# Attention row sums: reciprocal and multiplication in four column quarters, one behind each of four probability tiles

**Profile.** The page is one execution under the profiler, slowest core; times in us unless marked ns, Lnnn a source line. Parts: engine busy times, 40 slices in busy tenths (PEclk is TensorE's granted clock), DMA queues, the critical chain, the costliest instruction groups (busy, mean ns, idle before and its releaser), DMA issues. The chain is left out here.

```text
span 2511.8 us, 33435 instructions
## 1 busy us (share of the span) xinstructions
PE 2386.3 (95%) x13256; PEld 1512.5 (60%) x13256; DVE 1904.8 (76%) x2473; ACT 1026.3 (41%) x1443; POOL 149.3 (6%) x112
## 2 busy tenths in 40 slices
PE   5999999999998899999999999999998999989897
PEld 4666666666665444444444444444456888877676
DVE  3778878788888888888888888888874876663566
ACT  3333332333332555555555555555542333323322
POOL 0100100100100300000000000000002000005100
PEclk9999999999999899999999999999999999999898
DMA  3223323323332322223322222232221000042100
GB/s 130 90 107 109 105 105 109 105 105 109 105 108 90 127 85 84 85 75 85 85 85 78 85 84 85 72 87 78 85 67 43 1 1 1 1 139 101 47 1 17
DMA packets 109452, 198.54 MB, mean 79 GB/s; under 512 B 11761, under 2 KB 24049, under 8 KB 109297
## 3 DMA queue, kind: packets, MB, share of 16 engines
q1 hardware_dynamic: 109296, 196.40, 24.0%
HBM read 119.56 MB, written 76.81 MB: 78 GB/s over the span
## 5 line engine op out<-in xcount | busy, mean ns | idle before, releaser
L514 DVE TENSOR_TENSOR sums<-sums,probs 128x1024 f32<-128x1024 f32 x496 | 610.5, 1231 | 165.4 <-ACT probs L553 157.4
L305 DVE TENSOR_REDUCE maxima<-sc 128x2 f32<-128x1024 f32 x512 | 603.1, 1220 | 161.0 <-PE sc L372 161.0
L553 ACT ACTIVATE probs<-sc 128x1024 f32<-128x1024 f32 x512 | 512.5, 1022 | 459.2 <-PE sc L581 459.1
L593 PE MATMUL po<-probs,v 128*64 128x512 f32 x2048 | 496.7, 606 | 0.0
L578 PE MATMUL sc<-q,k_hi 64*128 64x512 f32 x2048 | 433.6, 420 | 18.8 <-DVE k_lo L488 18.8
L578 PEld LDWEIGHTS sc<-q,k_hi 64*128 64x128 f32 x2048 | 193.4, 185 | 259.8 <-issue 97.4
L346 PE MATMUL work<-ctxT,wk 128*128 128x512 f32 x1152 | 301.0, 406 | 8.2 <-POOL ctxT L295 8.2
L357 PE MATMUL work<-wv,ctxT 128*128 128x512 f32 x1152 | 300.2, 405 | 0.0
L593 PEld LDWEIGHTS po<-probs,v 128*64 128x64 f32 x2048 | 124.5, 136 | 242.9 <-issue 168.9
L346 PEld LDWEIGHTS work<-ctxT,wk 128*128 128x128 f32 x1152 | 207.5, 189 | 94.2 <-issue 46.2
L357 PEld LDWEIGHTS work<-wv,ctxT 128*128 128x128 f32 x1152 | 207.3, 189 | 85.8 <-issue 46.5
(11 more groups left out here) (234 smaller groups left out, 2307.8 us busy)
## 6 DMA issues: line engine op xcount, KB each, us to landing
keys<-k_out SPq DMA_DIRECT2D x128, 256.0 KB, 2.0
values<-v_out SPq DMA_DIRECT2D x32, 1024.0 KB, 4.3
k_raw<-keys SPq DMA_DIRECT2D x128, 256.0 KB, 2.8
v<-values SPq DMA_DIRECT2D x128, 256.0 KB, 2.6
ctx_raw<-in_ctx SPq DMA_DIRECT2D x16, 768.0 KB, 4.8
w_raw<-in_L_attn_w SPq DMA_DIRECT2D x8, 1024.0 KB, 14.3
w_chunk<-in_L_ffn_w_gate SPq DMA_DIRECT2D x16, 176.0 KB, 2.7
quantised_gate<-w_chunk SPq DMA_DIRECT2D x16, 176.0 KB, 1.8
```

Source lines behind the costliest of these rows:

```text
L305: dve.tensor_reduce(t.maxima[:, j, qt, :, g], sc[:, m % 2], AX.X, ALU.max).then_inc(sc_free, 1)
L514: dve.tensor_tensor(s, s, probs[:, i % PS], ALU.add).then_inc(sum_dve, 1)
L553: act.activation(probs[:, i % PS], sc[:, i % 2], ACT.Exp, scale=SCALE).then_inc(p_done, 1)
L593: mm = pe.matmul(po[heads_of(h), g % 2, :], v[:, pair % VS, kt, heads_of(h)], probs[:, i % PS, h, :], start=(n == 0), stop=(n == PER - 1))
```

**Starting point.**

| what | value |
|---|---|
| time, median of 3 runs | 2513.21 us (2512.03 to 2516.26) |
| profiled execution: its time / its span | 2513.55 us / 2511.8 us |
| PE busy over the span | 2386.3 us (95%) |
| DVE busy over the span | 1904.8 us (76%) |
| ACT busy over the span | 1026.3 us (41%) |
| two passes of PE in a row, their starts | 1099.93 and 1103.86 us |
| 24 us in the middle of a group (1040 to 1064): PE / DVE busy | 24.00 / 20.01 us |
| first and last start of the normalising reciprocal | 974.1 and 1863.2 us |

**Task.**

```python
q = (x @ Wq).reshape(b, n, h, d).transpose(0, 2, 1, 3)
k = (context @ Wk).reshape(b, -1, h, d).transpose(0, 2, 1, 3)
v = (context @ Wv).reshape(b, -1, h, d).transpose(0, 2, 1, 3)
sim = jnp.einsum('bhid,bhjd->bhij', q, k) * scale
attn = jax.nn.softmax(sim, axis=-1)
out = jnp.einsum('bhij,bhjd->bhid', attn, v)
out = out.transpose(0, 2, 1, 3).reshape(b, n, h * d)
return out @ Wo + bo
```

**Change tried.**

`normalise` works on one quarter of the columns, 128 of 512, and is called four times: behind the tiles n = 8, 9, 10 and 11 of the next group, or four times in a row for the last group. The semaphore counts that others wait for become four per group. ScalarE's copy goes from n = 10 to n = 13, VectorE's `outputs_lo` from n = 12 to n = 16.

```diff
-            def normalise(g):
+            def normalise(g, qt):
+                c = slice(qt * P, (qt + 1) * P)
                 dve.wait_ge(l_full, g + 1)
-                dve.reciprocal(l_inv[:], pl[:]).then_inc(l_done, 1)
-                dve.wait_ge(l_done, g + 1)
-                if g:
+                dve.reciprocal(l_inv[:, c], pl[:, c]).then_inc(l_done, 1)
+                dve.wait_ge(l_done, g * TT + qt + 1)
+                if g and qt == 0:
                     dve.wait_ge(on_lo, g)
-                dve.tensor_tensor(on[:], po[:, g % 2], l_inv[:], ALU.mult).then_inc(on_done, 1)
+                dve.tensor_tensor(on[:, c], po[:, g % 2, c], l_inv[:, c], ALU.mult).then_inc(on_done, 1)
...
-                if g and n == 8:
-                    normalise(g - 1)
-                if g and n == 12:
+                if g and 8 <= n < 8 + TT:
+                    normalise(g - 1, n - 8)
+                if g and n == 16:
                     outputs_lo(g - 1)
...
-            normalise(G - 1)
+            for qt in range(TT):
+                normalise(G - 1, qt)
...
-                act.wait_ge(on_done, g + 1)
+                act.wait_ge(on_done, (g + 1) * TT)
...
-                if g and n == 10:
+                if g and n == 13:
                     outputs_hi(g - 1)
...
-                    pe.wait_ge(on_done, g - 1)
+                    pe.wait_ge(on_done, (g - 1) * TT)
...
-                    pe.wait_ge(l_done, g)
+                    pe.wait_ge(l_done, g * TT)
```

**Predicted.** TensorE was taken to bound the weighting stage, waiting for VectorE's normalisation in one hole per group. 2513.2 us, less 3.9 for seven smaller holes, plus 0.8 at the stage's end, gave 2510.1 us, range 2507.6 to 2512.8.

**Effect.** About level: a run takes 0.17% less time than it did.

| | before | after |
|---|---|---|
| time, median of 18 runs each | 2513.15 us (2511.65 to 2516.80) | 2509.26 us (2505.77 to 2510.92) |
| ratio | | 0.9983, 95% interval 0.9977 to 0.9990 |
| profiled execution: time / span | 2513.55 / 2511.8 us | 2510.92 / 2509.2 us |
| PE / DVE busy | 2386.3 / 1904.8 us | 2387.0 / 1910.1 us |
| scores' wait for `k_lo` inside the stage, 7 times | 12.7 us | 8.8 us |

What follows compares the result with a forecast made beforehand.

Steps and rivals of the forecast that it cites:

- The old hole closes: At the `k_lo` of n = 9: with one quarter ahead, the 1.87 us hole per group, 13.1 us over seven, closes.
- A new hole at n = 13: The hole moves to the `k_lo` at n = 13, 1.31 us late; 0.56 us smaller, 3.9 us over seven groups.
- No hole after it: The next `k_lo`, at n = 17, was to have about 1 us to spare.
- What the split costs: Ahead of the `k_lo` at n = 13: four quarters take 4.76 us against 3.99 for the whole, +0.77 us.
- what the later place of `outputs_lo` gives: `outputs_lo` leaves the path ahead of the `k_lo` at n = 13, saving 0.60 us start to start.
- The bare end grows: At the stage's end the last group's normalisation lies bare and grows by 0.8 us.
- The strongest way to end slower: A quarter costs 1.5 us, not 1.19: holes of 2.55 us, 2 us more at the end, about 2520 us; slower 0.05.

**Why the prediction was right.**

The prediction was 2510.1 us (2507.6 to 2512.8), most likely within 0.2% of before; measured were 2509.26 us and a ratio of 0.9983. Main cause of the outcome: TensorE still waits for VectorE once per group, seven times in the run, because VectorE's backlog of normalising work delays `k_lo`, the rounding rest of the next four tiles' keys; but this hole in TensorE's work moved from the `k_lo` made at tile n = 9 of the group to the one at n = 13 and shrank from 1.87 to 1.32 us. Groups of 129.26 us became groups of 128.70 us in the traces, 7 x 0.56 = 3.9 us gained, less 0.8 us at the stage's end.

- **The old hole closes.** Expected: with a quarter instead of the whole normalisation ahead of the `k_lo` at n = 9, this `k_lo` is done in time. It ended 0.98 us before its pass started on time. Right.
- **A new hole at n = 13, of 1.31 us.** The argument was that VectorE, once it has all the normalising work within four tiles, catches up no sooner than before, while TensorE, not held back at n = 9, asks for its next `k_lo` 1.87 us earlier. The trace has the `k_lo` 12.86 us after the first reciprocal, as worked out, and the passes 5.25 us apart instead of 3.93: 1.32 us. Right. That it is the backlog ahead of this `k_lo` is shown by runs of the changed kernel with its VectorE work altered: an instruction of 0.60 us put ahead of it made the hole 1.92 us; two halves, 0.5 us cheaper than four quarters, made it 0.79 us and the time 2504.69 us; the quarters spread over four pairs left no hole and took 2499.66 us, against 2512.39 us of the kernel before beside them.
- **No hole after it.** The `k_lo` at n = 17 was to have about 1 us to spare; in the second group it ended at 1121.01 us for a pass at 1122.45, 1.44 us ahead, and the trace has no eighth wait for `k_lo` between 975 and 1990 us. Right.
- **What the split costs, and what the later place of `outputs_lo` gives.** Expected were +0.77 and -0.60 us ahead of the `k_lo` at n = 13, +0.17 together; it started 0.17 us later after the first reciprocal than before. The quarter's reciprocal was put at 0.95 us and its multiplication at 0.29 us; they took 0.950 and 0.292 us. The later place is worth its 0.60 us only beside the split: by itself, with the normalisation whole, it gave 2512.31 us and the old holes. And the split is worth something only beside the later place: with that place filled by another instruction as long as `outputs_lo`, a group without half clock took 129.30 us against 129.26 before (the split with `outputs_lo` itself left at n = 12 was not run). So neither half of the change gives the gain alone. The Trainium skill, page "VectorE: DVE Perf Modes", section "The TRN2 errata — SBUF-src ops pay a fixed extra latency per instruction", gives (N + 151) / 0.96 ns for an fp32 tensor_tensor add of N columns, checked there at 512 and 2048; from it come estimates of 291, 424 and 691 ns for 128, 256 and 512 columns. By that rule the 151 cycles are paid per piece. The traces agree for the normalising multiplication, which took 292, 425 and 691 ns.
- **The bare end grows.** +0.8 us expected, 0.78 measured.
- **The strongest way to end slower**, a quarter at 1.5 us instead of 1.19 through its dependent wait, did not come: a quarter took 1.19 us from its start to the next instruction's, and its multiplication started 0.03 us behind the end of its reciprocal.
- **What the sum left out.** A hole was priced at its own length, which is too little where half clock follows it. In the kernel before, one of the seven holes of 1.87 us was followed by a stretch at half clock that cost another 1.58 us; in the changed kernel, whose holes are 1.32 us, there was none. The medians differ by 3.9 us where holes and tail explain 3.1. That such stretches, more frequent before than after, make up this difference is argued, not shown: there is one trace of each kernel, and 0.8 us is inside the interval. The granted clock of whole runs points the same way, 0.9811 on average for the changed kernel (18 runs) and 0.9808 for the kernel before (21 runs, beside the experiments), but each run's clock is on record to 0.001 only. The stages ahead of and behind the change moved by -1.8 and +3.9 us between these two traces with the same instructions in them, so the difference of the two spans (2.6 us) shows less than the comparison of the groups.

**What to carry to other kernels.**

When work on a side engine is cut up to get out of the way of a deadline, look at the next deadline too. Here the backlog there was 0.17 us larger, and closing the first hole made the next deadline fall due 1.87 us earlier. Spread the pieces so that each interval between deadlines has room for its piece (a quarter per pair: no hole, 2499.66 us), rather than as closely as the loop allows (a quarter per tile: 2509.26 us), and take as few pieces as the room asks for, since each costs extra (1.19 us for a quarter, where a quarter of the whole's 3.99 us is 1.00). Before such a change, work out per deadline what stands ahead of it on the engine, and when it will be due once the earlier holes are gone.

**What the runs showed of the hardware.**

A short idle time of TensorE can cost more than itself. Busy times in three stretches of the kernel before: with the hole ahead of the pass at 1497.45 us, just behind it, and some us later (stretch, its length, busy us of PE, PEld, DVE, ACT and POOL with counts, the granted clock as a share of full speed, share of the DMA engines, GB/s):

```profile
1491.00:1497.00 6.00, 4.64 (x28) 1.91 (x24) 5.97 (x6) 2.97 (x4) 0.00 (x0) 1.00 0.14 44
1499.00:1501.00 2.00, 2.00 (x10) 0.81 (x8) 2.00 (x4) 1.87 (x3) 0.00 (x0) 0.50 0.25 90
1504.00:1512.00 8.00, 8.00 (x52) 3.98 (x50) 6.01 (x10) 4.41 (x5) 0.00 (x0) 1.00 0.29 90
```

The granted clock is 1.00 (2.4 GHz) with the hole, falls to 0.50 (1.2 GHz) shortly after work has resumed, and is back at 1.00 in the third stretch. That group took 130.84 us instead of 129.26. The same in the run of the changed kernel with an instruction of 0.60 us added at n = 12, at its hole between 1240 and 1246 us:

```profile
1240.00:1246.00 6.00, 4.24 (x26) 1.91 (x24) 5.97 (x10) 2.46 (x4) 0.00 (x0) 1.00 0.48 149
1247.00:1249.00 2.00, 2.00 (x12) 1.47 (x10) 1.68 (x5) 1.12 (x2) 0.00 (x0) 0.50 0.48 139
```

Of the seven holes of each trace, such a stretch followed one in the kernel before (holes of 1.87 us), one where only ScalarE's copy and `outputs_lo` were moved (1.87 us), three with the added instruction (1.92 us), none in the changed kernel (1.32 us) and none with two halves in place of the quarters (0.79 us). So 5 of 21 long holes, 0 of 14 short ones; whether 1.92 us is worse than 1.87 these counts don't settle. With the added instruction the kernel took 2515.57 us, 2 us more than its holes and tail account for; two more such stretches than before, at a cost of 1.5 to 1.6 us each, are enough to cover that. Its other runs fit this: their granted clock is 0.9798 on average (10 runs) against 0.9808 for the kernel before (21 runs), and 0.001 of 2512 us is 2.5 us of full clock lost, the cost of one to two such stretches more per run (an estimate). That the length of a hole decides whether the clock falls is suggested by these counts, not shown.

The Trainium skill, page "TensorE: Matmul & The Clock Gate", section "What's actually happening", says that the throttled state is the default and that activity releases it. The traces agree as far as this, that between the first and the last normalisation the clock fell only behind holes, while the unbroken passes between them kept 1.00.
